# Output projections in three products of rounded parts, with the delta, start and end of a fused attention and expert kernel rearranged

**Trace summary.** One profiled execution on the slowest core, in us unless ns is written; L12 is line 12 of the kernel. 1 busy time (PEld: TensorE's weight loads), 2 busy tenths in 40 slices (PEclk: granted clock), 3 DMA queues, 4 the chain that ended last, 5 costly groups with the idle time before them and its releaser, 6 DMA issues.

```text
span 170.5 us, 4397 instructions
## 1 busy us (share of the span) xinstructions
PE 161.7 (95%) x1696; PEld 134.9 (79%) x1696; DVE 138.6 (81%) x381; ACT 123.7 (73%) x241; POOL 76.8 (45%) x136
## 2 busy tenths in 40 slices
PE   7999999999999999999999999879998999999992
PEld 5887769888799798887996768549875988797791
DVE  0868769879798797897997998999899986699563
ACT  3186889977979979979999976649783938744810
POOL 2354540884864837828946338134604060024000
PEclk9999999999999999999999999999999999999999
DMA  5999430020110100000000000000030003000303
GB/s 169 382 302 376 155 123 4 2 65 0 19 49 4 62 4 0 0 4 4 2 4 0 6 0 0 0 4 0 2 123 0 4 0 123 0 6 0 123 0 123
DMA packets 7188, 9.55 MB, mean 56 GB/s; under 512 B 640, under 2 KB 5120, under 8 KB 7168
## 3 DMA queue, kind: packets, MB, share of 16 engines
q1 hardware_dynamic: 6880, 8.76, 15.2%
q10 hardware_dynamic: 288, 0.52, 0.9%
HBM read 7.18 MB, written 2.10 MB: 54 GB/s over the span
## 4 chain that ended last, share of the span: by engine, by line
PE 65%; DVE 27%; issue 3%; POOL 2%; ACT 1%; POOLq 0%; DVEq 0%
PE bank L265 40%; PE bank_s L265 13%; PE bank L515 7%; DVE gc_lo L1016 3%; DVE p_sb L827 3%; PE bank L275 3%; DVE g_sb L1010 3%; DVE w L983 2%; DVE h2t_lo L948 2%; POOL e L1242 2%; DVE y_sb L873 2%; DVE y_sb L870 1%; DVE st L878 1%; DVE y_sb L1004 1%; DVE ctxn L842 1%
## 5 line engine op out<-in xcount | busy, mean ns | idle before, releaser
L827 DVE TENSOR_SCALAR p_sb<-e_sb,e_cap 128x512 f32<-128x512 f32 x32 | 20.8, 672 | 3.3 <-ACT e_sb L646 3.2
L646 ACT ACTIVATE e_sb<-bank_s 128x512 f32<-128x512 f32 x32 | 17.6, 604 | 1.7 <-PE bank_s L265 1.6
L265 PE MATMUL bank_s<-qbd,kt_sb 64*128 64x128 f32 x256 | 18.6, 285 | 0.3 <-ACT e_sb L646 0.3
L606 ACT ACTIVATE qbd<-bank,bq_place,const_sb 128x256 f32<-128x256 f32 x30 | 14.5, 563 | 6.0 <-PE bank L265 5.9
L729 ACT ACTIVATE g_sb<-bank_s,const_sb 128x512 f32<-128x512 f32 x16 | 10.9, 685 | 10.9 <-PE bank_s L265 10.7
L265 PEld LDWEIGHTS bank_s<-qbd,kt_sb 64*128 64x128 f32 x256 | 15.5, 187 | 3.4 <-issue 2.1
L618 ACT ACTIVATE kt_sb<-bank,bk_par,const_sb 128x256 f32<-128x256 f32 x30 | 14.8, 602 | 4.5 <-PE bank L265 4.5
L515 PE MATMUL bank<-wup_hi,gc_hi 128*128 128x256 f32 x64 | 15.6, 285 | 1.3 <-ACT gc_hi L734 1.3
L265 PE MATMUL bank<-wo_sb,ctxn 128*128 128x256 f32 x64 | 15.8, 390 | 0.0
L515 PE MATMUL bank<-wup_lo,gc_hi 128*128 128x256 f32 x64 | 15.3, 279 | 0.0
L1165 POOL TENSOR_SCALAR ve<-mv 128x2 f32<-128x2 f32 x8 | 1.6, 201 | 29.4 <-DVE mv L884 29.4
(11 more groups left out here) (167 smaller groups left out, 476.9 us busy)
## 6 DMA issues: line engine op xcount, KB each, us to landing
ctx_sb<-in_ctx_t SPq DMA_DIRECT2D x8, 256.0 KB, 2.9
out_y<-y_sb SPq DMA_DIRECT2D x8, 256.0 KB, 2.2
x_sb<-in_x SPq DMA_DIRECT2D x1, 1024.0 KB, 5.8
x_sb<-in_x SPq DMA_DIRECT2D x2, 256.0 KB, 4.6
x_sb<-in_x SPq DMA_DIRECT2D x1, 512.0 KB, 6.7
wdn_sb<-in_wdn SPq DMA_DIRECT2D x1, 512.0 KB, 6.3
wup_sb<-in_wup SPq DMA_DIRECT2D x1, 512.0 KB, 6.9
bgb_sb<-in_rows_bgb SPq DMA_DIRECT2D x1, 384.0 KB, 5.8
```

Of the source, the lines that this page charges most:

```text
L265: return nc.tensor.matmul(o, w, m, start=first, stop=last)
L606: done = nc.scalar.activation(qbd[:, slot, hf, j, :], src, ACT.Identity, bias=bq_place[:, hf, j:j + 1], scale=place[:, j:j + 1])
L646: nc.scalar.activation(e_sb[:, b % 2, :].rearrange("p (h r q) -> p r h q", h=KT, r=2), src[:, b % 2], ACT.Exp, scale=SCORE_SCALE).then_inc ...
L827: V.tensor_scalar(p_sb[:, b, :, :, :].rearrange("p h j s -> p (h j s)"), e_sb[:, b % 2, :], e_cap[:, bass.ds(c * BPC + b, 1)], E_LO, ALU.m ...
```

**Old kernel.**

| what | value |
|---|---|
| time, median of 3 runs | 172.73 us (172.68 to 173.49) |
| profiled execution: time, span | 172.24 us, 170.5 us |
| PE (TensorE products) busy | 161.7 us, 95% |
| DVE (VectorE) busy | 138.6 us, 81% |
| ACT (ScalarE) busy | 123.7 us, 73% |
| POOL (GpSimd) busy | 76.8 us, 45% |
| chain that ended last | PE 65%, DVE 27%, issue 3%, POOL 2%, ACT 1% |

**Task.**

```python
def attention(hs, ctx, mask):              # hs = layernorm(x)
    q, k, v = hs @ Wq.T + bq, ctx @ Wk.T + bk, ctx @ Wv.T + bv
    p = softmax(clip(mask(q @ k.T / 4), -50, 50))
    delta = rs * ((p @ v) @ Wo.T + bo)     # the output projection
    return (delta - mean(delta)) / sqrt(var(delta) + 1e-5) * gamma + beta
x = x + attention(layernorm(x), ctx, mask)
h2 = layernorm(x)
comb = top2 softmax weights of h2 @ gate_w.T, normed to sum 1
experts = sum_e comb[e] * (gelu(h2 @ wd[e].T + bd[e]) @ wu[e].T + bu[e])
x = x + experts + gelu(h2 @ ws_d.T + bs_d) @ ws_u.T + bs_u
```

**Change tried.** The output projections of chunks 0 to 5 become three products of rounded parts; ScalarE rounds the context, GpSimd subtracts. The four parts lie in the buffer `gc_lo`, which the experts use later. VectorE norms the delta in two fused steps a tile, without ScalarE's scaling, and two chunks later instead of three. The loads, the first products, the statistics, the last group and GpSimd's copies (`rest_of_shared`) are put in another order.

```diff
-XB = ((0,), (1,), (2, 3), (4, 5), (6, 7))
+XB = ((0,), (1,), (2, 3), (4, 5), (6,), (7,))
-DELTA_IN = {3: 0, 4: 1, 5: 2, 6: 3, 7: 4}
+DELTA_IN = {2: 0, 3: 1, 4: 2, 5: 3, 6: 4, 7: 5}
+STATS_IN = {1: 3, 3: 4, 4: 5}
...
+        ctxn_hi, ctxn_lo, wo_hi, wo_lo = (gc_lo[:, n, :].rearrange("p (k t) -> p k t", k=KT) for n in range(PM))
...
+            load_ctx(0)
             nc.sync.dma_start(xs[:, 0:TPC], xv[:, 0:TPC]).then_inc(x0_in, 16)
-            load_ctx(0)
             nc.sync.dma_start(const_sb[:, :], ident_d).then_inc(ident_in, 16)
+            load_ctx(1)
             nc.sync.dma_start(wq_sb[:, :, :], wq).then_inc(wq_in, 16)
             nc.sync.dma_start(xs[:, TPC:2 * TPC], xv[:, TPC:2 * TPC]).then_inc(x1_in, 16)
-            load_ctx(1)
...
-            for j in range(NCH):
+            for j in range(NCH - 1):
...
+            for t in range(TPC):
+                sp.wait_ge(out_ready, NCH + t)
+                n = (NCH - 1) * TPC + t
+                nc.sync.dma_start(out[n * P:(n + 1) * P, :], tile(y_sb, NCH - 1, t)).then_inc(stored, 16)
...
             def project_out(c):
...
+                if c > NCH - 3:
+                    for t in range(TPC):
+                        for k in range(KT):
+                            done = matmul(b_o[:, t * H:(t + 1) * H], ctxn[:, k, t * P:(t + 1) * P],
+                                          wo_sb[:, k, :], k == 0, k == KT - 1)
+                else:
+                    if c == 0:
+                        pe.wait_ge(w_rest, 1)
+                    pe.wait_ge(ctxn_hi_ready, c + 1)
+                    pe.wait_ge(ctxn_lo_ready, c + 1)
+                    for t in range(TPC):
+                        o, tok = b_o[:, t * H:(t + 1) * H], slice(t * P, (t + 1) * P)
+                        for k in range(KT):
+                            matmul(o, ctxn_hi[:, k, tok], wo_hi[:, k, :], k == 0, False)
+                            matmul(o, ctxn_hi[:, k, tok], wo_lo[:, k, :], False, False)
+                            done = matmul(o, ctxn_lo[:, k, tok], wo_hi[:, k, :], False, k == KT - 1)
...
             def experts_up(g):
...
+                else:
+                    add_hi(tiles[:TPC + 1], wait=True)
+                    pe.wait_ge(gc_lo_ready, PM * (g + 1))
+                    for o, tok in tiles[:TPC]:
+                        done = add_lo(o, tok)
+                    done.then_inc(u_psum, 1)
+                    add_hi(tiles[TPC + 1:])
+                    for o, tok in tiles[TPC:]:
+                        add_lo(o, tok).then_inc(u_psum, 1)
...
-            values(0, range(1))
+            values(0)
             pe.wait_ge(ident_in, 16)
             transpose_h(0)
-            values(0, range(1, BPC // 2))
+            pe.wait_ge(k0_ready, 2)
+            keys(1)
             pe.wait_ge(wq_in, 16)
             first_queries()
-            pe.wait_ge(k0_ready, 2)
-            keys(1)
...
+                if 0 < c < NCH - 1:
+                    act.wait_ge(ctxn_ready, c)
+                    if c > 1:
+                        act.wait_ge(o_psum, c - 1)
+                    nc.scalar.activation(ctxn_hi[:, :, :], ctxn[:, :, :], ACT.Copy).then_inc(ctxn_hi_ready, 1)
...
-            def scale_delta(c):
-                act.wait_ge(coef_o, c + 1)
-                for t in range(TPC):
-                    n = c * TPC + t
-                    done = nc.scalar.activation(tile(y_sb, c, t), tile(y_sb, c, t), ACT.Identity,
-                                                bias=nmc_d[:, n:n + 1], scale=coef_d[:, n:n + 1])
-                done.then_inc(u_ready, 1)
...
             def add_delta(c):
...
-                V.tensor_tensor(rows, rows, gamma_sb.unsqueeze(1).broadcast_to([P, TPC, H]),
-                                ALU.mult).then_inc(weighed_delta, 1)
+                dve.wait_ge(coef_o, c + 1)
+                for t in range(TPC):
+                    done = V.scalar_tensor_tensor(tile(y_sb, c, t), tile(y_sb, c, t), mvo[:, t, 0:1], gamma_sb,
+                                                  ALU.subtract, ALU.mult)
+                done.then_inc(weighed_delta, 1)
                 dve.wait_ge(weighed_delta, c + 1)
-                V.tensor_tensor(chunk(y_sb, c), chunk(y_sb, c), chunk(x_sb, c), ALU.add).then_inc(y_ready, 1)
+                for t in range(TPC):
+                    n = c * TPC + t
+                    done = V.scalar_tensor_tensor(tile(y_sb, c, t), tile(y_sb, c, t), coef_d[:, n:n + 1],
+                                                  tile(x_sb, c, t), ALU.mult, ALU.add)
+                done.then_inc(y_ready, 1)
...
-                if g == 1:
-                    add_delta(6)
-                    y_stats(6)
                 if nxt:
                     split_h2t(2 * g + 2)
                     split_h2t(2 * g + 3)
-                if g == 0:
-                    add_delta(5)
-                    y_stats(5)
-                    delta_stats(NCH - 1)
+                if g < 2:
+                    add_delta(6 + g)
                 if g == 1:
-                    add_delta(7)
                     y_stats(7)
                 for m in range(PM):
                     weigh_experts(g, m)
+                if g == 0:
+                    y_stats(6)
+                    delta_stats(NCH - 1)
...
-                    write(2 * g + 1)
+                    for t in range(TPC):
+                        write_tile(2 * g + 1, t)
...
+            def rest_of_attention(c):
+                pool.wait_ge(ctxn_hi_ready, c + 1)
+                if c:
+                    pool.wait_ge(o_psum, c)
+                G.tensor_tensor(ctxn_lo[:, :, :], ctxn[:, :, :], ctxn_hi[:, :, :].bitcast(f32),
+                                ALU.subtract).then_inc(ctxn_lo_ready, 1)
+                pool.wait_ge(ctxn_lo_ready, c + 1)
...
             def rest_of_shared(g):
 
                 pool.wait_ge(hs_rounded, g + 1)
+                pool.wait_ge(comb_ready, g + 1)
                 G.tensor_copy(hs_ct[0:BOT, :], hs_hl[0:BOT, :]).then_inc(hs_copied, 1)
```

More of the change, by code:

```diff
@@ L115, in xattn_moe @@
         veo, pwo = sb("veo", [P, TPC]), sb("pwo", [P, TPC])
-        nm_o, coef_d = sb("nm_o", [P, TPC]), sb("coef_d", [P, NCH * TPC])
-        nmc_d = sb("nmc_d", [P, NCH * TPC])
+        coef_d = sb("coef_d", [P, NCH * TPC])
         st2, mv2 = sb("st2", [P, TPC, 6]), sb("mv2", [P, TPC, 2])
@@ L153, in xattn_moe, with u_tile @@
         b_u = (banks[7], banks[0])
+        def u_tile(g, half, t):
+            if (g, half, t) == (NG - 1, 1, 1):
+                return b_d[0][:, 0:H]
+            return b_u[half][:, t * H:(t + 1) * H]
         b_ct = b_bc[0][:, 0:GR // 2].bitcast(bf16)
@@ L174, in xattn_moe @@
                                                    sem("p_pw1"), sem("coef1"))
-        p_nm1, p_nm2, mvo_free = sem("p_nm1"), sem("p_nm2"), sem("mvo_free")
+        p_nm1, p_nm2 = sem("p_nm1"), sem("p_nm2")
         bias_psum, bias_ready = sem("bias_psum"), sem("bias_ready")
@@ L184, in xattn_moe @@
                                                     sem("ctxn_ready"), sem("o_psum"))
+        ctxn_hi_ready, ctxn_lo_ready = sem("ctxn_hi_ready"), sem("ctxn_lo_ready")
         dent_ready, rec_ready = sem("dent_ready"), sem("rec_ready")
@@ L187, in xattn_moe @@
         p_veo, p_pwo, xb_ready, coef_o = sem("p_veo"), sem("p_pwo"), sem("xb_ready"), sem("coef_o")
-        u_ready, y_ready, stats2_raw, stats2 = (sem("u_ready"), sem("y_ready"), sem("stats2_raw"),
-                                                sem("stats2"))
+        y_ready, stats2_raw, stats2 = sem("y_ready"), sem("stats2_raw"), sem("stats2")
         p_ve2, p_pw2, coef2 = sem("p_ve2"), sem("p_pw2"), sem("coef2")
@@ L206, in xattn_moe @@
         gc_hi_ready, gc_lo_ready = sem("gc_hi_ready"), sem("gc_lo_ready")
-        weighed_delta, p_coef = sem("weighed_delta"), sem("p_coef")
+        weighed_delta = sem("weighed_delta")
         u_psum, out_ready = sem("u_psum"), sem("out_ready")
@@ L256, in _ @@
                                   chunk(y_sb, j).rearrange("p (t d) -> p t d", d=H)).then_inc(stored, 16)
-            sp.wait_ge(stored, 16 * NCH)
+            for t in range(TPC):
+                sp.wait_ge(out_ready, NCH + t)
+                n = (NCH - 1) * TPC + t
+                nc.sync.dma_start(out[n * P:(n + 1) * P, :], tile(y_sb, NCH - 1, t)).then_inc(stored, 16)
+            sp.wait_ge(stored, 16 * (NCH - 1 + TPC))
         @block.tensor
@@ L378, in project_out @@
                     pe.wait_ge(bias_ready, 1)
-                for t in range(TPC):
-                    for k in range(KT):
-                        done = matmul(b_o[:, t * H:(t + 1) * H], ctxn[:, k, t * P:(t + 1) * P],
-                                      wo_sb[:, k, :], k == 0, k == KT - 1)
+                if c > NCH - 3:
[14 more added lines that the diff above has]
+                            done = matmul(o, ctxn_lo[:, k, tok], wo_hi[:, k, :], False, k == KT - 1)
                 done.then_inc(o_psum, 1)
@@ L412, in attend @@
                     if c == 1:
```

(100 more changed lines are left out.)

**After the run.** The edit cost 4.0% of the run time.

The changed kernel took 180.12 us (180.04 to 180.17) against 173.04 us before in the same rounds, a ratio of 1.0405 (95% interval 1.0377 to 1.0434): 4% slower. The profiled execution has a span of 178.4 us where it was 170.5.

The account below looks back on a forecast made before the run. TensorE was taken as the limit in the chunks and from 132 us on, with the chain through VectorE at the hand-over. Savings of 1.2 (projections) + 2.2 (hand-over) + 0.4 (last write) = 3.8 us gave 168.9 us, range 167.2 to 170.9.

Parts of the forecast that it names:

- TensorE stays the limit of the chunks: While the chunks attend, TensorE is the limit and the chain of waits runs on it alone.
- fit in those 4 us: Between complete context (71.08) and projection (75.09), ScalarE's rounding and GpSimd's subtraction, roughly 2 us together, come in time.
- the 1.21 us write of the expert weights: At the hand-over to the experts, beside GpSimd's shared copies: should drop to about 0.2 us, twice.
- The way to the slower side: In each chunk, a late GpSimd subtraction slows VectorE: six waits of 1 us, about 174.9 us; slower had chance 0.05.
- The projections themselves: Output projections of six chunks: 1.64 us each falls to about 1.4 to 1.5, saving 0.2 each, 1.2 in all.
- The hand-over to the experts: From 91.3 to 132.1 us: 4.4 us off VectorE, gain capped at 3.5 by TensorE's work, counted as 2.2.
- The end: From 132 us on, TensorE is the limit again; only the halved last write saves, about 0.4 us.
- The start: Reordered start, counted as zero: keys cover less of the query placement, but begin earlier.

**Why the prediction was wrong.**

The forecast was 168.9 us, faster with a chance of 0.87; it came to 180.12.

The main cause is that GpSimd's new subtraction, one a chunk, brought GpSimd's large operations into the time in which VectorE norms the delta, and that VectorE's four fused steps are held up by them: 4.8 us in chunk 4 instead of the 1.75 us that the same steps take with GpSimd idle. What VectorE makes behind the delta, the capped weights of the softmax, came late to TensorE (6.3 us of waits in the whole kernel, 0.5 before). In chunks 4 and 5 TensorE waited another 2.7 us for GpSimd itself, for the rounding rest of a context that stood far back in its queue. Chunks 2 to 7 took 8.7 us more. With the projections put back in fp32 alone, and the fused delta kept, the kernel took 173.12 us, 7.0 us less. With only GpSimd's order turned, so that the subtraction came last, it took 177.87 us: a single operation met the steps in chunks 2 and 3, but TensorE then waited 2.0 us for the subtraction in chunks 4 and 5. With the delta in its old two operations it took 176.41 us, and there the plain operation was held in the same way (1.73 us instead of 0.69).

Point by point:

- The step that failed is that TensorE stays the limit of the chunks, because the rounding and the subtraction "fit in those 4 us" before the projection. TensorE idled 7.0 of 64.9 us there, where it had been full. The two operations did fit: TensorE never waited for them in the changed kernel. But whether a result is in time is one question, and what the operation does to VectorE beside it, and to what stands behind it in GpSimd's queue, is another, and only the first went into the sum. The price was in view: the forecast itself put down the 1.21 us write of the expert weights to GpSimd's copies, and did not carry that over to the new GpSimd operation or to the new form of the delta, for which it had no term in the chunks.
- The way to the slower side was named in part: a subtraction that arrives late and slows VectorE in each chunk, 174.9 us, in a forecast that gave 0.05 to slower. The engine was right; the subtraction itself was not late, and the size was too small, because not one operation but up to three in a row meet the delta.
- The projections themselves were right: 1.42 us instead of 1.62, and the one chunk with the new projection and no delta took 10.97 instead of 11.26 us, 0.29 against 0.2 forecast.
- The hand-over to the experts was right: from the start of chunk 7 to the first up projection of the second group the kernel takes 38.7 instead of 41.0 us (101.16 to 139.89 against 91.13 to 132.14), 2.3 us less where 2.2 were forecast.
- The end was not: 0.4 us were forecast for the halved last write, but from there to the end the kernel takes 38.5 us, where it took 38.3. It does end sooner after TensorE's last product (2.6 instead of 3.3 us), but the rearranged products of the last group take as much longer (6.5 instead of 5.8 us).
- The start was counted as zero and cost 1.70 us: with the old order of loads and first products alone put back the kernel took 178.42 us. The forecast saw that the keys no longer cover the placing of the queries and set an earlier begin against it; but the first block of x is loaded second now, its statistics begin 1.4 us later, and so the queries begin at 12.20 instead of 9.67 us.
- The spread statistics of x had no term. In the kernel with fp32 projections they make chunks 4 and 5 1.85 us longer: their coefficients stand in GpSimd's queue ahead of the rest of a context, for which TensorE then waits 1.50 us. With fp32, the statistics in chunk 1 and the old start the kernel took 171.31 us, faster than before by 0.8%. The 2.4 us that are missing up to the forecast are less than what the projections would have gained (six times 0.29 us, not to be had here without the subtraction) and what chunks 2 and 3 then lost to a late GpSimd and a late load (1.2 us), 2.9 us together; that sum is an estimate and was not run.

**What to carry to other kernels.**

Work given to an idle GpSimd is not free when VectorE works beside it: before moving it there, ask which VectorE operations with two inputs in SBUF will stand beside it, and price each with a full GpSimd operation. Cutting one VectorE operation into several offered GpSimd more places to step in between in this kernel. An engine with much slack (GpSimd was busy 47% of the span) can still ruin a stage by being late: follow its queue in order, chunk by chunk, instead of adding up its busy time, and ask what else waits behind a new operation.

**What the runs showed of the hardware.**

- A fused step with two inputs in SBUF (128x256) took 0.47 us alone and about 1.49 us when a GpSimd operation of 1.3 us that reads SBUF ran beside it; an operation of 128x512 went from 0.69 to 1.73 us. An operation on VectorE with one of its two inputs in PSUM (`ctxn<-bank,ctxn`) took 0.69 us beside GpSimd and without. That agrees with the Trainium skill, page "SBUF — State Buffer", section "Who interferes with whom", which says that a VectorE instruction with two SBUF inputs contends with a GpSimd instruction that reads SBUF, and that one with a single SBUF input outside its two-port modes does not.
- Two caps, operations with one input tensor in SBUF, took 0.87 us together with GpSimd at small operations and 1.93 us beside its large ones. The same section of the Trainium skill counts this kind among those that can take the port pair that both engines share, which the trace bears out.
- The holds came one for each instruction: three GpSimd operations in a row, of 1.29 to 1.35 us, lengthened four fused steps by 3.1 us (4.81 - 1.75).
